# A language-model tower on one core: the products of v and the turned probabilities as one run of twelve heads instead of three groups of four

## The chip, the cores and the metric

The kernel runs on one core of one Trainium2 chip. The metric is the device time of one execution in microseconds (us), lower is better. Three executions of the kernel before took 929.54, 930.39 and 936.58 us; the median is 930.39 us.

A core has a matrix engine (PE, whose weight loads are listed as PEld), a vector engine (DVE), a scalar engine (ACT), GpSimd (POOL), an engine that only starts transfers (SP), and 16 DMA engines. Each runs its own instructions in order and waits for the others at semaphores. PE reads its weights (the stationary operand) and the moving operand from on-chip memory and writes to eight accumulation banks, which DVE and ACT empty.

## What is computed

Token embeddings of 32 sequences of 128 tokens (width 192) pass through a graph mixing step with a layernorm, one attention block with twelve heads of width 64, and a mixture of eight experts of which each token takes two. The change lies in the attention:

```
Q = heads(x @ Wq + bq); K = heads(x @ Wk + bk); V = heads(x @ Wv + bv)
band[n, i] = Q[n] . K[n + i - 32]    (65 diagonals; zero outside)
scores = pad(band, 128 columns)      (the 63 others hold zero)
out = softmax(scores) @ V            (per head)
return heads_joined(out) @ Wo + bo
```

## The kernel before: tiles, stages, order

The program has two blocks, one behind the other. The first does embedding, mixing, attention and routing; the second runs the experts. The change touches the first alone.

The first block runs in steps `s`, one per sequence of 128 tokens. Every engine's instructions are written out by hand, step by step, in a loop over `s`; even and odd steps have different lists, and two sequences (a pair `p`) share the projections. In step `s` PE works on three generations at once:

- For the pair `p + 1`, the next queries and keys: `qk(p + 1, j)`, ten products of 256 columns each (L1112), three units in an even step and three in an odd one.
- For the sequence `s`: `scores(s, 0)` and `scores(s, 1)` (L1136; eight heads, then four; the contraction is over 64 rows) and the values, `values` (L1120). ACT copies the scores out, a DMA writes them to memory with a slant, and another reads the 65 diagonals back (`band_in`). DVE takes the maximum (`maximum`, L824), POOL subtracts it, ACT takes the exponential (`exps`), DVE sums and divides (`normalise`, L833 to L843).
- For the sequence `t = s - 2`: the probabilities are turned, four heads at a time (`turn_prob(t, u)`, L1146, u = 0, 1, 2), into an accumulation bank. They are copied out to `probT` by ACT for u = 0 and 2 and by DVE for u = 1 (`turned`). Then `weigh(t, u)` (L1161) multiplies four heads of v with four heads of `probT`. Its stationary operand is 128 x 64, half the array's columns; even heads write to the lower 64 partitions and odd heads to the upper. ACT copies the result to `oT` in two parts (`o_t(t, 0)` for heads 0 to 7, `o_t(t, 1)` for the rest), and `output(t)` (L1169) multiplies with Wo.

The next pair's x is made on the side: in an odd step DVE makes `x` (`x_parts`, L798 and a copy at L750) behind `normalise`, and PE turns it (`turn_x`, L1101). In an even step PE turns the normalised output of a finished pair for the router (`turn_x2`, L1181).

Queries and keys, values and turnings share three banks in a ring. The order of their units is fixed in `ring_order`, and a unit may start once the unit three places before it has been copied out:

```
if odd:
    row = [u[0], q[0], u[1], v[0], u[2], q[1], v[1], q[2], v[2]]
else:
    row = [u[0], q[0], u[1], q[1], u[2], v[0], q[2]]
```

`weigh` has no place in the ring. It waits for the copy of its own turning, and writes to a bank pair of its own:

```
def weigh(t, u):
    evicted(pe, ("turn", t, u))
    ...
    for h in range(4 * u, 4 * u + 4):
        r = 64 * (h % 2)
        mm = pe.matmul(ps_oT[r:r + 64, h // 2, :], v[:, t % 4, h * HD:(h + 1) * HD], probT[:, h, :], ...)
    if u:
        mm.then_inc(oT_mm, 1)
```

Steps run from 0 to 35. Turnings and `weigh` are in steps 2 to 33; `turn_x` is in the odd steps up to 27. Every few pairs DVE also chooses experts for a batch of tokens (`choose`, at the end of steps 11, 19, 25 and 29 and after). From step 30 on POOL and SP load the experts' output weights.

Of the kernel before, what the change touches and what calls it, by code (L numbers as in the profile page):

```python
# [74 lines left out]
def attention_block(nc, dram, shared):  # L75
# [5 lines left out]
    with ctx:  # L81
# [478 lines left out]
        def _(act):  # L560
# [67 lines left out]
            def o_t(t, half):  # L628
                c0, c1 = ((0, 4), (4, 6))[half]
                act.wait_ge(oT_mm, 2 * t + half + 1)  # L630
                if t:
                    act.wait_ge(attn_mm, t)
                copy(oT[:, c0:c1, :], ps_oT[:, c0:c1, :]).then_inc(oT_ev, 1)

            def x2_t(q):
                act.wait_ge(x2T_mm, q + 1)
                if q:
                    act.wait_ge(logit_mm, q)
                copy(x2T[:].rearrange("p j c s -> p (j c s)"), ps_m[0:DC]).then_inc(x2T_ev, 1)
# [38 lines left out]
            for s in range(LAST_STEP + 1):  # L678
                p, t, odd = s // 2, s - 2, s % 2
                a, q = p + 2, p - 2  # L680
                here, turn, more = s < B, 0 <= t < B, s < B and p + 1 < NP
                if not odd:
# [11 lines left out]
                        qk(p + 1, 1)  # L694
                    if turn:
                        turned(t, 2)
                        o_t(t, 0)
                    if 0 <= q < NP:
                        x2_t(q)
                    if turn:  # L700
                        o_t(t, 1)
                    if s == B:
# [9 lines left out]
                else:  # L712
# [9 lines left out]
                        values(s - 1, 1)  # L722
                    if turn:
                        turned(t, 2)
                        o_t(t, 0)
                    if more:
                        qk(p + 1, 4)
                    if turn:
                        o_t(t, 1)
                    if s == B + 1:  # L730
                        out_high(3)
# [333 lines left out]
        def _(pe):  # L1065
# [153 lines left out]
            for s in range(LAST_STEP + 1):  # L1219
# [3 lines left out]
                if not odd:  # L1223
# [11 lines left out]
                        project(a)  # L1235
                    if turn:
                        turn_prob(t, 1)
                        weigh(t, 0)
                    if more:
                        qk(p + 1, 1)  # L1240
                    if turn:
                        turn_prob(t, 2)
                        weigh(t, 1)
                    if 0 <= q < NP:
                        turn_x2(q, min(a + 1, NP), len([s_ for s_ in PLACE_AT if s_ < s]))
                    if here:
                        values(s, 0)
                    if turn:
                        weigh(t, 2)
                    if more:  # L1250
                        qk(p + 1, 2)
                    if 0 <= q < NP:
# [3 lines left out]
                else:  # L1256
# [9 lines left out]
                        turn_prob(t, 1)  # L1266
                    if here:
                        scores(s, 1)
                    if turn:
                        weigh(t, 0)  # L1270
                    if here:
                        values(s - 1, 1)
                    if turn:
                        turn_prob(t, 2)
                        weigh(t, 1)
                    if more:
                        qk(p + 1, 4)
                    if turn:
                        weigh(t, 2)
                    if here:  # L1280
                        values(s, 0)
                    if more:
# [366 lines left out]
```

## Time and profile before

| what | value |
|---|---|
| median of three executions | 930.39 us |
| the profiled execution | 930.67 us |
| its span, first to last instruction | 928.6 us |
| PE busy | 816.4 us (88%) |
| DVE / ACT / POOL busy | 557.9 / 441.6 / 487.1 us (60 / 48 / 52%) |
| mean granted TensorE clock | 0.954 of full speed |
| first block, up to the last routing | about 0 to 575 us |
| experts | about 600 to 928 us |

The span is what the profile's windows are counted in; 2.07 us of the profiled time lie around it. A timeline row gives the start of a group of equal instructions, the time from its first start to its last end, the engine, the line, the operation and tiles, and how many there are. A matrix product in full float format shows as two records. Because PE is pipelined, the end of one group overlaps the start of the next; what a group costs is the distance from its start to the start of the next.

### The profile page before, as it was taken

What the parts mean: (1) busy time and instruction counts of PE and PEld (TensorE: products, weight loads), DVE (VectorE), ACT (ScalarE), POOL (GpSimd) and SP (SyncE); (2) the same over time, 40 slices, a digit from 0 to 9 for tenths busy, and PEclk for the clock granted to TensorE, in tenths of its full rate; (3) what the DMA queues carried; (4) which work ended last, traced back from release to release, by engine and by line L of the source; (5) the groups of instructions that cost most, each with busy time, mean ns of one, the idle gap of its engine ahead of it and who ended that gap; (6) DMA issues with size and microseconds to landing.
All of it is one profiled execution on the core that took longest, in us unless ns stands there. A gap on an engine that the chain in (4) does not pass through costs nothing. (4 is left out here: it accounts for less than half of the span.)

```text
span 928.6 us, 19651 instructions
## 1 busy us (share of the span) xinstructions
PE 816.4 (88%) x6264; PEld 739.5 (80%) x6264; DVE 557.9 (60%) x1435; ACT 441.6 (48%) x873; POOL 487.1 (52%) x476
## 2 busy tenths in 40 slices
PE   1377999999999999999998762199999999999995
PEld 1276888888888888898887642198999999999995
DVE  1645767766776768776765448345555555555553
ACT  3034555555555555565564522144444444444442
POOL 4364443554357555755344756226666556656653
PEclk9988999999999999999999966599999999999998
DMA  8115545554564656554566770287533333333210
GB/s 195 43 41 142 142 123 156 145 140 113 143 164 121 164 115 157 150 126 120 128 159 127 189 218 21 66 269 204 88 53 52 53 57 51 55 54 54 36 19 1
DMA packets 161773, 103.42 MB, mean 111 GB/s; under 512 B 76663, under 2 KB 148537, under 8 KB 161677
## 3 DMA queue, kind: packets, MB, share of 16 engines
q1 hardware_dynamic: 142125, 75.79, 32.3%
q0 software_dynamic: 18640, 24.02, 13.3%
q10 hardware_dynamic: 912, 2.36, 1.0%
q8 instruction: 57, 0.93, 0.5%
q14 instruction: 39, 0.32, 0.2%
HBM read 52.45 MB, written 51.28 MB: 112 GB/s over the span
## 5 line engine op out<-in xcount | busy, mean ns | idle before, releaser
L1411 POOL DMA_INDIRECT out_rows<-ffn_yw,ffn_pair x71 | 111.9, 1576 | 119.4 <-DMA out_rows<-ffn_yw,ffn_pair 69.2
L1534 PE MATMUL ps_h<-w_in_all,ffn_xT 128*128 (+1 forms) x710 | 144.3, 349 | 0.5 <-issue 0.5
L1534 PEld LDWEIGHTS ps_h<-w_in_all,ffn_xT 128*128 128x128 f32 (+1 forms) x710 | 114.7, 191 | 17.8 <-issue 0.9
L1485 DVE TENSOR_TENSOR ffn_y_part<-ps_y,ffn_out_b 128x192 f32<-128x192 f32 x71 | 25.4, 358 | 131.5 <-PE ps_y L1557 131.5
L1449 ACT ACTIVATE ffn_hT_hi<-ps_hT 128x512 fp32r<-128x512 f32 (+1 forms) x142 | 62.0, 489 | 84.5 <-PE ps_hT L1546 84.5
L1441 ACT ACTIVATE ffn_h<-ps_h 128x768 f32<-128x768 f32 x71 | 57.7, 813 | 80.2 <-PE ps_h L1534 80.2
L419 POOL TENSOR_TENSOR prob<-prob,band_max 128x780 f32<-128x780 f32 x32 | 48.9, 1529 | 87.6 <-DVE band_max L828 87.5
L1557 PE MATMUL ps_y<-w_out,ffn_hT_hi 128*128 x426 | 93.0, 354 | 0.7 <-ACT ffn_hT_hi L1449 0.7
L1399 POOL DMA_INDIRECT ffn_x<-x_rows,ffn_pair x71 | 74.5, 1050 | 35.9 <-issue 20.2
L562 ACT ACTIVATE score<-ps_s 128x1024 f32<-128x1024 f32 x64 | 51.9, 811 | 83.2 <-PE ps_s L1136 83.2
L439 POOL DMA_INDIRECT slots<-entry,pos x64 | 67.6, 1057 | 18.6 <-issue 17.8
L1120 PE MATMUL ps_r<-w_v,xT 128*128 128x384 f32 (+1 forms) x320 | 74.6, 363 | 0.0
L1478 DVE TENSOR_TENSOR ffn_hT_lo<-ps_hT,ffn_hT_hi 128x512 fp32r<-128x512 f32 (+1 forms) x142 | 72.6, 553 | 3.2 <-ACT ffn_hT_hi L1449 1.1
L1557 PEld LDWEIGHTS ps_y<-w_out,ffn_hT_hi 128*128 128x128 f32 x426 | 72.1, 189 | 1.1 <-issue 0.9
L1161 PE MATMUL ps_o<-probT,v 128*64 128x128 f32 x768 | 65.0, 291 | 8.7 <-DVE probT L750 4.4
L1169 PE MATMUL ps_o<-w_o,oT 128*128 128x192 f32 x384 | 71.0, 336 | 0.5 <-ACT oT L562 0.5
L1112 PE MATMUL ps_r<-xT,w_q 128*128 128x256 f32 (+1 forms) x480 | 70.9, 296 | 0.0
L1112 PE MATMUL ps_r<-xT,w_k 128*128 128x256 f32 (+1 forms) x480 | 67.8, 289 | 2.2 <-ACT v L562 1.2
L1146 PE MATMUL ps_r<-ident,prob 128*128 128x128 f32 x384 | 59.7, 279 | 8.7 <-DVE prob L843 7.6
L1112 PEld LDWEIGHTS ps_r<-xT,w_q 128*128 128x128 f32 (+1 forms) x480 | 61.9, 194 | 4.8 <-issue 4.8
L1112 PEld LDWEIGHTS ps_r<-xT,w_k 128*128 128x128 f32 (+1 forms) x480 | 61.2, 191 | 5.2 <-issue 2.4
L1169 PEld LDWEIGHTS ps_o<-w_o,oT 128*128 128x128 f32 x384 | 63.6, 195 | 0.7 <-ACT oT L562 0.7
(181 smaller groups left out, 1689.3 us busy)
## 6 DMA issues: line engine op xcount, KB each, us to landing
shear<-score SPq DMA_DIRECT2D x32, 768.0 KB, 4.4
prob<-shear SPq DMA_DIRECT2D x32, 390.0 KB, 4.0
w_in_all<-w_up SPq DMA_DIRECT2D x7, 1152.0 KB
w_out<-in_wout POOLq DMA_DIRECT2D x8, 576.0 KB, 9.7
up_raw<-in_wi SPq DMA_DIRECT2D x8, 384.0 KB
w_up<-up_hi SPq DMA_DIRECT2D x8, 384.0 KB
w_up<-up_raw SPq DMA_DIRECT2D x8, 384.0 KB
w_up<-up_hi SPq DMA_DIRECT2D x16, 192.0 KB
```

The source lines that it names most:

```text
L439: pool.indirect_dma_start(slots, bass.IndirectOffsetOnAxis(ap=pos[:, c, n:n + 1], axis=0), entry[:, c, n, :], None).then_inc(scattered, 16)
L1112: mm = pe.matmul(bank[:, h * 2 * S:(h + 1) * 2 * S], w_split[m][0:n, cw, c0:c0 + P], xT[p % 3][0:n, cx, :], start=i == 0, stop=i == len(TE ...
L1120: mm = pe.matmul(bank[:, 0:A // 2], xT[p % 3][0:k, cx, j * S:(j + 1) * S], w_v[0:k, cw, half * (A // 2):(half + 1) * (A // 2)], start=i == ...
L1146: mm = pe.transpose(bank[:, (h % 4) * S:(h % 4 + 1) * S], prob[:, t % 3, h], ident[:])
L1161: mm = pe.matmul(ps_oT[r:r + 64, h // 2, :], v[:, t % 4, h * HD:(h + 1) * HD], probT[:, h, :], start=True, stop=True)
L1169: mm = pe.matmul(ps_attn, oT[:, c, :], w_o[:, c, :], start=c == 0, stop=c == AC - 1)
L1399: pool.indirect_dma_start(x[k][:], None, x2_rows, bass.IndirectOffsetOnAxis(ap=token(t), axis=0), bounds_check=T - 1, oob_is_err=False).th ...
L1411: pool.indirect_dma_start(out, bass.IndirectOffsetOnAxis(ap=token(t), axis=0), yw[t % 3][:], None, bounds_check=T - 1, oob_is_err=False, c ...
L1449: act.activation(hT_hi[:, c0:c1, :], ps_hT[:, c0 * P:c1 * P].rearrange("p (c s) -> p c s", s=P), ACT.Copy).then_inc(hT_high, 1)
L1478: dve.tensor_tensor(hT_lo[:, c0:c1, :], ps_hT[:, c0 * P:c1 * P].rearrange("p (c s) -> p c s", s=P), hT_hi[:, c0:c1, :].bitcast(f32), ALU.s ...
L1534: mm = pe.matmul(ps_h[t % 2][:, c0:c1], xT[k][0:n, cx, :], w_in[0:n, bass.ds(e, 1), cw, c0:c1].rearrange("p o f -> p (o f)"), start=i == 0 ...
L1557: mm = pe.matmul(ps_y[:, 0:n], hT[:, c, :], w_out[:, bass.ds(e, 1), c, 0:n].rearrange("p o n -> p (o n)"), start=c == 0 and hT is hT_hi, s ...
```

## The change

In both kinds of step, PE's three calls of `weigh` move to one place behind the third turning. In an even step `weigh(t, 0)` stood behind the second turning and `weigh(t, 1)` behind the third; both move behind `values(s, 0)`, to where `weigh(t, 2)` stands. In an odd step `weigh(t, 0)` stood behind `scores(s, 1)` and `weigh(t, 1)` behind the third turning; both move behind `qk(p + 1, 4)`. The ring's order stays. On ACT, the first copy of the result, `o_t(t, 0)`, moves one place back: behind `x2_t(q)` in an even step and behind `qk(p + 1, 4)` in an odd one. No instruction is added or left out.

```
@@ ACT, even step @@
                         turned(t, 2)
-                        o_t(t, 0)
                     if 0 <= q < NP:
                         x2_t(q)
+                    if turn:
+                        o_t(t, 0)
                     if turn:
                         o_t(t, 1)
@@ ACT, odd step @@
                         turned(t, 2)
-                        o_t(t, 0)
                     if more:
                         qk(p + 1, 4)
                     if turn:
+                        o_t(t, 0)
                         o_t(t, 1)
@@ PE, even step @@
                     if turn:
                         turn_prob(t, 1)
-                        weigh(t, 0)
                     if more:
                         qk(p + 1, 1)
                     if turn:
                         turn_prob(t, 2)
-                        weigh(t, 1)
                     if 0 <= q < NP:
                         turn_x2(q, min(a + 1, NP), len([s_ for s_ in PLACE_AT if s_ < s]))
                     if here:
                         values(s, 0)
                     if turn:
-                        weigh(t, 2)
+                        for u in range(3):
+                            weigh(t, u)
@@ PE, odd step @@
                         turn_prob(t, 1)
                     if here:
                         scores(s, 1)
-                    if turn:
-                        weigh(t, 0)
                     if here:
                         values(s - 1, 1)
                     if turn:
                         turn_prob(t, 2)
-                        weigh(t, 1)
                     if more:
                         qk(p + 1, 4)
                     if turn:
-                        weigh(t, 2)
+                        for u in range(3):
+                            weigh(t, u)
                     if here:
                         values(s, 0)
```

PE's order in an even step (step 4), from the second turning to `output`, stood so before. `ps_r<-ident,prob` is a turning, `ps_o<-probT,v` is `weigh`, `ps_r<-xT,w_q` is `qk`, `ps_m<-ident,x` is `turn_x2`, `ps_r<-w_v,xT` is `values`.

```order
L1146 MATMUL ps_r<-ident,prob 128x128 x4
L1161 MATMUL ps_o<-probT,v 64x128 x4
L1112 MATMUL ps_r<-xT,w_q 128x256 x10
L1146 MATMUL ps_r<-ident,prob 128x128 x4
L1161 MATMUL ps_o<-probT,v 64x128 x4
L1181 MATMUL ps_m<-ident,x 96x128 x4
L1120 MATMUL ps_r<-w_v,xT 128x384 x5
L1161 MATMUL ps_o<-probT,v 64x128 x4
L1112 MATMUL ps_r<-xT,w_q 128x256 x10
L1188 MATMUL ps_m<-w_router,x2T 128x8 x4
```

With the change the same stretch of PE reads as follows (all line numbers of PE are one higher).

```order
L1147 MATMUL ps_r<-ident,prob 128x128 x4
L1113 MATMUL ps_r<-xT,w_q 128x256 x10
L1147 MATMUL ps_r<-ident,prob 128x128 x4
L1182 MATMUL ps_m<-ident,x 96x128 x4
L1121 MATMUL ps_r<-w_v,xT 128x384 x5
L1162 MATMUL ps_o<-probT,v 64x128 x12
L1113 MATMUL ps_r<-xT,w_q 128x256 x10
L1189 MATMUL ps_m<-w_router,x2T 128x8 x4
```

Three groups of four `weigh` have become one of twelve, and two places where they stood between full-width work are closed.

PE's order in an odd step (step 5), from the second turning to `turn_x`, stood so before; `ps_s<-qk_even` is `scores(s, 1)` and `ps_m<-ident,x` here is `turn_x`.

```order
L1146 MATMUL ps_r<-ident,prob 128x128 x4
L1136 MATMUL ps_s<-qk_even 128x128 x4
L1161 MATMUL ps_o<-probT,v 64x128 x4
L1120 MATMUL ps_r<-w_v,xT 128x384 x5
L1146 MATMUL ps_r<-ident,prob 128x128 x4
L1161 MATMUL ps_o<-probT,v 64x128 x4
L1112 MATMUL ps_r<-xT,w_k 128x256 x10
L1161 MATMUL ps_o<-probT,v 64x128 x4
L1120 MATMUL ps_r<-w_v,xT 128x384 x5
L1112 MATMUL ps_r<-xT,w_k 128x256 x10
L1101 MATMUL ps_m<-ident,x 128x128 x4
```

With the change:

```order
L1147 MATMUL ps_r<-ident,prob 128x128 x4
L1137 MATMUL ps_s<-qk_even 128x128 x4
L1121 MATMUL ps_r<-w_v,xT 128x384 x5
L1147 MATMUL ps_r<-ident,prob 128x128 x4
L1113 MATMUL ps_r<-xT,w_k 128x256 x10
L1162 MATMUL ps_o<-probT,v 64x128 x12
L1121 MATMUL ps_r<-w_v,xT 128x384 x5
L1113 MATMUL ps_r<-xT,w_k 128x256 x10
L1102 MATMUL ps_m<-ident,x 128x128 x4
```

Here the first group goes from behind the scores and the second from behind the third turning; both join the third.

## Rows read from the trace of the kernel before

**Rows 1.** Busy time by stretch: length, then PE, PEld, DVE, ACT, POOL; granted clock; DMA share; GB/s.

```profile
300.00:330.00 30.00, 30.00 (x259) 26.77 (x258) 20.77 (x47) 17.16 (x33) 17.47 (x19) 1.00 0.58 146
500.00:530.00 30.00, 24.27 (x198) 20.45 (x197) 16.18 (x44) 14.12 (x25) 18.69 (x19) 0.94 0.88 206
```

**Rows 2.** Groups by line, PE, 85 to 500 us: records | busy, mean ns | idle before.

```profile
L1161 PE MATMUL ps_o<-probT,v 128*64 128x128 f32 x672 | 55.2, 285 | 0.0
```

**Rows 3.** Timeline of PE, even step 16, second turning to router: start, us, what.

```profile
300.92 0.60 PE L1146 MATMUL ps_r<-ident,prob 128*128 128x128 f32 x4
...
304.46 0.64 PE L1181 MATMUL ps_m<-ident,x 128*96 128x128 f32 x4
304.86 1.12 PE L1120 MATMUL ps_r<-w_v,xT 128*128 128x384 f32 x5
305.91 0.66 PE L1161 MATMUL ps_o<-probT,v 128*64 128x128 f32 x8
306.50 1.45 PE L1112 MATMUL ps_r<-xT,w_q 128*128 128x256 f32 x10
307.79 0.96 PE L1188 MATMUL ps_m<-w_router,x2T 96*128 96x8 f32 x8
```

**Rows 4.** Timeline of PE, odd step 17, scores to output.

```profile
310.73 1.16 PE L1136 MATMUL ps_s<-qk_even 64*128 64x128 f32 x16
311.82 0.66 PE L1146 MATMUL ps_r<-ident,prob 128*128 128x128 f32 x4
312.23 1.44 PE L1112 MATMUL ps_r<-xT,w_k 128*128 128x256 f32 x10
313.51 0.60 PE L1146 MATMUL ps_r<-ident,prob 128*128 128x128 f32 x4
314.04 0.72 PE L1136 MATMUL ps_s<-qk_even 64*128 64x128 f32 x8
314.69 0.66 PE L1161 MATMUL ps_o<-probT,v 128*64 128x128 f32 x8
315.27 1.14 PE L1120 MATMUL ps_r<-w_v,xT 128*128 128x384 f32 x5
...
317.38 1.46 PE L1112 MATMUL ps_r<-xT,w_k 128*128 128x256 f32 x10
318.76 0.66 PE L1161 MATMUL ps_o<-probT,v 128*64 128x128 f32 x8
319.35 1.14 PE L1120 MATMUL ps_r<-w_v,xT 128*128 128x384 f32 x5
320.33 1.36 PE L1112 MATMUL ps_r<-xT,w_k 128*128 128x256 f32 x10
321.53 0.60 PE L1101 MATMUL ps_m<-ident,x 128*128 128x128 f32 x4
321.97 2.12 PE L1169 MATMUL ps_o<-w_o,oT 128*128 128x192 f32 x12
```

**Rows 5.** Timeline of PEld, the weight loads of two `qk`; brackets: idle before.

```profile
302.04 1.26 PEld L1112 LDWEIGHTS ps_r<-xT,w_q 128*128 128x128 f32 x10 [0.17 <-issue]
...
312.20 1.26 PEld L1112 LDWEIGHTS ps_r<-xT,w_k 128*128 128x128 f32 x10
```

**Rows 6.** Timeline of DVE: `turned(t, 1)` of step 16; last part of `x_parts` of step 17.

```profile
302.46 0.66 DVE L750 COPY probT<-ps_r 128x512 f32<-128x512 f32 x1
...
320.79 0.36 DVE L750 COPY x<-x 128x128 f32<-128x128 f32 x1
```

**Rows 7.** Timeline, step 12: PE's second turning, and `turned(t, 1)` on DVE.

```profile
240.77 0.60 PE L1146 MATMUL ps_r<-ident,prob 128*128 128x128 f32 x4
...
243.07 0.66 DVE L750 COPY probT<-ps_r 128x512 f32<-128x512 f32 x1
```

**Rows 8.** Timeline of PE, step 28: the third turning, which waits for DVE.

```profile
481.67 0.66 PE L1146 MATMUL ps_r<-ident,prob 128*128 128x128 f32 x4 [1.11 <-DVE qk_odd L750]
```

**Rows 9.** Who waited for whom, whole span: us in total, times, longest us.

```profile
DVE band_max L824 <- DMA prob<-shear: 21.5, 10, 9.0
```

More of the change, by code:

```diff
@@ L696, in _ @@
                         turned(t, 2)
-                        o_t(t, 0)
                     if 0 <= q < NP:
                         x2_t(q)
+                    if turn:
+                        o_t(t, 0)
                     if turn:
@@ L724, in _ @@
                         turned(t, 2)
-                        o_t(t, 0)
                     if more:
@@ L728, in _ @@
                     if turn:
+                        o_t(t, 0)
                         o_t(t, 1)
@@ L1237, in _ @@
                         turn_prob(t, 1)
-                        weigh(t, 0)
                     if more:
@@ L1242, in _ @@
                         turn_prob(t, 2)
-                        weigh(t, 1)
                     if 0 <= q < NP:
@@ L1248, in _ @@
                     if turn:
-                        weigh(t, 2)
+                        for u in range(3):
+                            weigh(t, u)
                     if more:
@@ L1268, in _ @@
                         scores(s, 1)
-                    if turn:
-                        weigh(t, 0)
                     if here:
@@ L1274, in _ @@
                         turn_prob(t, 2)
-                        weigh(t, 1)
                     if more:
@@ L1278, in _ @@
                     if turn:
-                        weigh(t, 2)
+                        for u in range(3):
+                            weigh(t, u)
                     if here:
```

## The prediction

> **What bounds the kernel now.** I read the table of windows first. In the middle of the first block PE is busy for all of 30 us, at the full clock, while DVE, ACT and POOL have 9 to 13 us of idle time each [rows 1]. Then the groups by line for PE from 85 to 500 us: 672 records of `weigh`, 24 in each of 28 steps (2 to 29), and no idle time ahead of any of them [rows 2]. So in these steps the end is set by PE's own list, and what counts is the distance from the start of one group to the start of the next. From step 30 on this no longer holds: between 500 and 530 us PE is busy for 24.27 us of 30 and the DMA engines for 0.88 of the time [rows 1]. There PE waits, and I count a saving on PE at nothing.
>
> Within the dense steps the timeline shows a price that is no wait. Four turnings of 128 columns last 0.41 us until the next group starts when a full-width `qk` follows (311.82 to 312.23), and 0.53 us when the scores follow, which use half the array's rows (313.51 to 314.04) [rows 4]. On PE's weight loads the same thing shows as idle time: the loads of a `qk` behind `weigh` have 0.17 us of it ahead of them, those of a `qk` behind a turning none [rows 5]. So going between half-array and full-array work costs PE something on each side.
>
> **What the change moves, and its price.** PE's instructions stay the same in number and kind; 28 dense steps lose two of three `weigh` groups as separate groups. I rebuild each step from start-to-start distances.
>
> Even step, from the second turning to the router. Before: 300.92 to 307.79, 6.87 us [rows 3]. After, in the new order: second turning ahead of a `qk` 0.41; that `qk` 1.28 (312.23 to 313.51) [rows 4]; third turning ahead of `turn_x2`, a pair that the trace doesn't show, 0.44 as for the turning of x ahead of `output` (321.53 to 321.97) [rows 4]; `turn_x2` 0.40 and values 1.05 [rows 3]; the run of twelve; the last `qk` 1.29 [rows 3]. For the run, four heads (8 records) take 0.59 (305.91 to 306.50) [rows 3]. What eight more records cost inside a run I take from the scores, the other half-array work: 16 records take 1.09 (310.73 to 311.82), 8 take 0.65, difference 0.44 [rows 4]. So 0.59 + 2 x 0.44 = 1.47. Sum: 0.41 + 1.28 + 0.44 + 0.40 + 1.05 + 1.47 + 1.29 = 6.34. Saved: 0.53 us. The unseen turning is bounded by 0.41 and 0.53, the saving by 0.44 and 0.56.
>
> Odd step, from the second turning to the third `qk`. Before: 313.51 to 320.33, 6.82 us. After: turning ahead of scores 0.53; scores 0.65; values 0.98 (319.35 to 320.33); third turning ahead of `qk` 0.41; `qk` ahead of `weigh` 1.38 (317.38 to 318.76); the run 1.47; values 0.98; all from [rows 4]. Sum 6.40. Saved: 0.42 us. Values directly behind scores are not in the trace; at 1.05 [rows 3] in place of 0.98 the saving is 0.35.
>
> A pair of steps saves 0.95 us, between 0.79 and 0.98; fourteen pairs save 13.3, between 11.1 and 13.7.
>
> A rule of the Trainium skill says why a switch costs: "TensorEngine Tiling (Array Packing)", section Tiling Modes, has it that changing the tiling mode, not just the tile, drains TensorE. Rows 5 agree, with 0.17 us of idle weight load at such a place and none elsewhere. The page gives no time, so by it alone the sum has no size.
>
> **What comes closer to a wait.** Four things are now nearer.
>
> First, `values(s, 0)` of an even step reuses the ring bank that `turned(t, 1)` empties on DVE. In step 16 that copy ends at 302.46 + 0.66 = 303.12 [rows 6]. From the second turning to these values PE will need 0.41 + 1.28 + 0.44 + 0.40 = 2.53 us, so they start at 300.92 + 2.53 = 303.45: 0.33 us to spare, no cost. Behind these values stand the run of twelve and everything after it. When DVE has chosen experts just before, it is late: in step 12 the copy ends at 243.07 + 0.66 = 243.73, and PE would be there at 240.77 + 2.53 = 243.30 [rows 7], a wait of 0.43. This is so for steps 12, 20 and 26: 1.3 us.
>
> Second, step 28: its third turning already waits 1.11 us for DVE [rows 8], so PE only comes there earlier. I count its whole saving, 0.5 us, as lost.
>
> Third, `turn_x` of an odd step waits for `x_parts`, which DVE does behind `normalise`; that chain hangs on `scores(s, 1)`, which the change does not move. In step 17 x is ready at 320.79 + 0.36 = 321.15 [rows 6] and PE takes it at 321.53 [rows 4]: 0.38 us to spare against 0.42 saved. That is 0.04 in each of 13 steps, 0.5 us in all. Behind `turn_x` stand `output`, the next values and the next step.
>
> Fourth, the diagonals come back by DMA at their own speed. DVE waited for them ten times over the span, 21.5 us in all, the longest 9.0 [rows 9]. With shorter steps they come later against PE. Where the maximum of an odd step is already waiting, up to the 0.53 of the even step before can be lost again. I take six of the ten in the dense steps at half of that: 6 x 0.27 = 1.6 us. Bounds: 0 and 10 x 0.53 = 5.3.
>
> Costed at nothing: `weigh(t, 0)` and `weigh(t, 1)` come later than before, so the copies that they wait for have more time. ACT's two copies to `oT` now stand together, but `output` still has a `qk` and the router (even) or values, `qk` and `turn_x` (odd) ahead of it, 1.29 us and more [rows 3, 4]. If that cover were gone, the first copy would show on PE for as long as a four-head copy takes. No DMA is issued earlier or later in any queue's order.
>
> Sum: 13.3 - 1.3 - 0.5 - 0.5 - 1.6 = 9.4 us. The profiled execution took 930.67 us, so 921.3; it is 0.28 above the median of the runs, so I forecast **921.0 us**.
>
> **Rivals.**
> *The waits don't appear.* DVE has 9 us of idle time in 30 [rows 1], and its copies may move up with PE. Then 13.3 to 13.7 are kept: 917. For it: 0.33 us of margin at the values; against it: the 0.38 of `x_parts` is a plain chain behind work that does not move.
> *The gain is given back.* The chains through DVE, POOL and the DMA pace the pair, and PE waits at `turn_x` or at the values for most of what it saved. With 5.3 us lost to the DMA and `turn_x` losing all of its 0.42 in 13 steps (5.5), 13.3 - 5.3 - 5.5 - 1.8 = 0.7 are left: 930. Halfway there it is 925.5. For it: the 0.38 us; against it: the idle time of DVE.
> *Nothing changes on PE.* The distances at a switch could be how starts are recorded, made up at the next group: then the 0.12 of a turning is no cost, and the time is 930.4. The step sums speak against it: they are whole stretches, not single gaps. The Trainium skill has a rule for this side too: "TensorE: Matmul & The Clock Gate", section Part 2: What happens when you issue a matmul, says that PE pulls weight loads ahead of running products when they go to the background buffer. By that rule a switch is hidden and the time is this rival's; rows 5 show 0.17 us that was not hidden.
> *Slower.* DVE's copy of the second turning gets late in every even step because its list waits for the diagonals ahead of it. Ten waits of 21.5 us are 2.15 each [rows 9]. At 2.15 later, PE waits 2.15 - 0.33 = 1.82 in each of 14 even steps, 25.5 us, against 13.3 saved: 943. It decides from 0.33 + 0.95 = 1.28 us of lateness per even step. Against it: the latest that I see is step 12, where the copy ends 2.96 us behind the start of the second turning in place of 2.20, 0.76 later [rows 3, 6, 7].
>
> **How the numbers follow.** My forecast (917.5 to 924.5) has 0.55; no waits 0.17; given back 0.19; nothing 0.04; slower 0.05. About 1% (9.3 us: 921.1 and 939.7) is what a measurement of this kernel can tell from no change. My forecast lies on that line, so a little over half of its chance counts as faster: 0.29 + 0.17 = 0.46. Slower is 0.05, the rest, 0.49, is same. The range runs from 914.5 (no waits, and 2.5 us from the tail that I counted at nothing) to 929.0, inside the case where the gain is given back; it leaves out about 0.15. My forecast's own range is 917.5 to 924.5.
>
> **What the changed profile would show.** Right: a pair of steps in the dense stretch, from one even scores group to the next, shorter by 0.8 to 1.0 us; the run of 24 records at about 1.5 us; the idle 0.17 of PEld gone ahead of the even step's first `qk`; small waits of PE for DVE at `turn_x` and, behind a choice of experts, at the values; 500 to 575 us the same length, only earlier. Wrong: the run of 24 at 3 x 0.59 = 1.77 us (then a switch costs nothing), `turn_x` waiting 0.3 us or more in most odd steps, or a longer stretch from 500 us on.

## The result and the profile after

The changed kernel took 921.55 us (median of eleven runs; the kernel before took 934.7 beside it, also eleven runs). The ratio is 0.9876, with a 95% interval from 0.9847 to 0.9905: faster by 1.2%, and the interval does not include 1. Run side by side, the kernel before was slower than the 930.39 us on which the prediction was made, so the comparison goes by the ratio: 0.9876 x 930.39 = 918.9 us, where 921.0 was forecast. The profiled execution took 920.9 us with a span of 918.8, in place of 928.6.

PE's own list first. The timeline of PE in step 16, from the second turning to the router (answers to [rows 3]); columns as there.

```profile
297.02 0.60 PE L1147 MATMUL ps_r<-ident,prob 128*128 128x128 f32 x4
297.38 1.44 PE L1113 MATMUL ps_r<-xT,w_q 128*128 128x256 f32 x10
298.66 0.60 PE L1147 MATMUL ps_r<-ident,prob 128*128 128x128 f32 x4
299.10 0.60 PE L1182 MATMUL ps_m<-ident,x 128*96 128x128 f32 x4
299.46 1.12 PE L1121 MATMUL ps_r<-w_v,xT 128*128 128x384 f32 x5
300.51 1.53 PE L1162 MATMUL ps_o<-probT,v 128*64 128x128 f32 x24
301.97 1.47 PE L1113 MATMUL ps_r<-xT,w_q 128*128 128x256 f32 x10
303.27 0.96 PE L1189 MATMUL ps_m<-w_router,x2T 96*128 96x8 f32 x8
```

From 297.02 to 303.27 are 6.25 us, in place of 6.87. The run of 24 records lasts from 300.51 to 301.97, 1.46 us. Then step 17, from the second turning to `output` (answers to [rows 4]).

```profile
309.00 0.60 PE L1147 MATMUL ps_r<-ident,prob 128*128 128x128 f32 x4
...
310.18 1.14 PE L1121 MATMUL ps_r<-w_v,xT 128*128 128x384 f32 x5
311.16 0.60 PE L1147 MATMUL ps_r<-ident,prob 128*128 128x128 f32 x4
311.52 1.44 PE L1113 MATMUL ps_r<-xT,w_k 128*128 128x256 f32 x10
...
315.33 1.36 PE L1113 MATMUL ps_r<-xT,w_k 128*128 128x256 f32 x10
317.38 0.66 PE L1102 MATMUL ps_m<-ident,x 128*128 128x128 f32 x4 [0.70 <-DVE x L751]
```

From 309.00 to 315.33 are 6.33 us, in place of 6.82. But then `turn_x` waits 0.70 us for DVE: this odd step gives back what it had saved, and more.

The weight loads of the even step (timeline of PEld, answers to [rows 5]): the first `qk` has no idle time ahead of it any more. What is left of such idle time stands on both sides of the run.

```profile
297.36 1.26 PEld L1113 LDWEIGHTS ps_r<-xT,w_q 128*128 128x128 f32 x10
...
300.51 1.29 PEld L1162 LDWEIGHTS ps_o<-probT,v 128*64 128x64 f32 x24 [0.25 <-issue]
301.97 1.26 PEld L1113 LDWEIGHTS ps_r<-xT,w_q 128*128 128x128 f32 x10 [0.17 <-issue]
```

The same 672 records of `weigh` now count 42.9 us of busy time in place of 55.2 (groups by line, PE, 85 to 500 us; answers to [rows 2]).

```profile
L1162 PE MATMUL ps_o<-probT,v 128*64 128x128 f32 x672 | 42.9, 277 | 0.0
```

Whole steps show what reaches the end. The starts of the first scores group of steps 9, 10 and 11 before (timeline of PE):

```profile
190.99 1.16 PE L1136 MATMUL ps_s<-qk_even 64*128 64x128 f32 x16
...
205.14 1.16 PE L1136 MATMUL ps_s<-qk_odd 64*128 64x128 f32 x16
...
220.78 1.16 PE L1136 MATMUL ps_s<-qk_odd 64*128 64x128 f32 x16
```

And of steps 9 to 13 after:

```profile
189.91 1.16 PE L1137 MATMUL ps_s<-qk_even 64*128 64x128 f32 x16
203.59 1.16 PE L1137 MATMUL ps_s<-qk_odd 64*128 64x128 f32 x16
218.60 1.16 PE L1137 MATMUL ps_s<-qk_odd 64*128 64x128 f32 x16
232.28 1.16 PE L1137 MATMUL ps_s<-qk_even 64*128 64x128 f32 x16
247.88 1.16 PE L1137 MATMUL ps_s<-qk_even 64*128 64x128 f32 x16
```

An odd step went from 14.15 to 13.68 us, an even one from 15.64 to 15.01 (15.02 in most), a pair from 29.79 to 28.69: 1.10 us less. The last step shown, step 12, takes 15.60: there DVE chose experts just before, and PE waits at the values (timeline of PE, answers to [rows 7]):

```profile
241.12 1.14 PE L1121 MATMUL ps_r<-w_v,xT 128*128 128x384 f32 x5 [0.34 <-DVE probT L751]
```

All that PE waited for in the span from 85 to 500 us (waits: us in total, times, longest; the second line answers to [rows 8]):

```profile
PE ps_m L1102 <- DVE x L751: 5.0, 4, 3.5
PE ps_r L1147 <- DVE qk_odd L751: 2.2, 1, 2.2
PE ps_r L1121 <- DVE probT L751: 0.9, 3, 0.3
PE ps_s L1137 <- ACT score L562: 0.6, 1, 0.6
```

The 3.5 of the first line is in step 1, where the kernel before waits as long. The other three waits at `turn_x`, 1.5 us together, are new, as are the three at the values. The 2.2 at the third turning are in step 29, not in step 28, where the kernel before waited 1.11 (timeline of PE):

```profile
486.96 1.11 PE L1147 MATMUL ps_r<-ident,prob 128*128 128x128 f32 x4 [2.15 <-DVE qk_odd L751]
```

Step 28 has no such wait now and takes 13.09 us in place of 14.71; step 29 takes 17.03 in place of 13.72. Together they are 1.69 us longer. In both kernels DVE's maximum of that step had waited for the diagonals, 2.23 us before and 4.36 after.

Two windows, one in the dense steps and one behind them (answers to [rows 1]):

```profile
285.00:315.00 30.00, 29.55 (x262) 27.31 (x261) 21.71 (x49) 17.31 (x33) 17.90 (x20) 1.00 0.61 144
500.00:530.00 30.00, 22.99 (x193) 20.01 (x191) 16.50 (x40) 15.02 (x27) 23.58 (x23) 0.91 0.82 187
```

DVE's waits for the diagonals (answers to [rows 9]) are 24.9 us in eleven over the whole span, in place of 21.5 in ten. Most of that lies in the tail. In the dense steps (85 to 470 us) they are these, first before, then after:

```profile
DVE band_max L824 <- DMA prob<-shear: 1.6, 4, 0.7
DVE band_max L825 <- DMA prob<-shear: 4.8, 7, 1.2
```

PE is no longer busy for the whole of the first window: the missing 0.45 us is a wait at `turn_x`. In the second it still waits for a quarter of the time, beside DMA engines that are busy for 0.82 of it. The sum over the span is this. I call the dense part the time from the first scores group of step 2 to that of step 28. It went from 387.7 to 377.6 us, 10.1 less. The way to step 2 was 2.3 us longer (89.0 in place of 86.7), and everything behind step 28 was 2.0 shorter: -10.1 + 2.3 - 2.0 = -9.8, the difference of the spans.

### The profile page after: what moved, and what is told of

It is laid out like the page before. It is cut to its first block and busy times, and to the rows that moved or that the text cites. A ratio compares the mean times of both kernels' runs of the same rounds, so it can differ in the third digit from the quotient of the medians.

```text
span 918.8 us, 19651 instructions
## 1 busy us (share of the span) xinstructions
PE 803.2 (87%) x6264; PEld 743.1 (81%) x6264; DVE 556.7 (61%) x1435; ACT 435.8 (47%) x873; POOL 490.4 (53%) x476
## 5 line engine op out<-in xcount | busy, mean ns | idle before, releaser
L1121 PEld LDWEIGHTS ps_r<-w_v,xT 128*128 128x128 f32 (+1 forms) x320 | 54.9, 193 | 6.6 <-issue 2.7
```

The lines of the kernel that those rows point to most:

```text
L1121: mm = pe.matmul(bank[:, 0:A // 2], xT[p % 3][0:k, cx, j * S:(j + 1) * S], w_v[0:k, cw, half * (A // 2):(half + 1) * (A // 2)], start=i == ...
```

## Experiments

The theory was the prediction's: a visit of a half-array group between full-width groups costs PE a fixed time, whichever group it is and wherever it stands. Rivals: the gain is the order of ACT's copies; it comes from where `weigh` stands relative to the copies that it waits for; or the group size by itself is what counts. The second question was where the rest of the gain goes. In all tables the ratio is to the kernel before, run beside each.

| kernel | median us | ratio (95%) | even / odd step | dense part |
|---|---|---|---|---|
| before | 934.5 to 935.5 | 1 | 15.64 / 14.16 | 387.7 |
| the change | 921.55 | 0.9876 (0.9847 to 0.9905) | 15.02 / 13.68 | 377.6 |
| e1_even_only | 924.9 | 0.9900 (0.9871 to 0.9930) | 15.02 / 14.18 | 381.8 |
| e2_odd_only | 926.56 | 0.9915 (0.9882 to 0.9948) | 15.64 / 13.67 | 381.9 |
| e3_pe_only | 924.24 | 0.9899 (0.9864 to 0.9934) | 15.02 / 13.68 | 377.3 |
| e4_two_groups | 928.79 | 0.9955 (0.9929 to 0.9980) | 15.28 / 14.00 | 382.2 |
| e12_run_behind_third | 923.54 | 0.9876 (0.9833 to 0.9918) | 14.96 / 13.76 to 13.88 | 377.9 |
| e5_wide_three | 947.69 | 1.0146 (1.0111 to 1.0180) | 16.04 / 14.68 | 399.9 |
| e6_wide_one | 947.79 | 1.0138 (1.0111 to 1.0165) | 16.04 / 14.69 | 401.6 |
| e7_x_first | 913.81 | 0.9776 (0.9745 to 0.9807) | 15.02 / 13.68 | 376.0 |
| e10_before_x_first | 929.83 | 0.9952 (0.9929 to 0.9975) | 15.64 / 14.16 | 388.6 |
| e8_choose_even | 917.17 | 0.9816 (0.9785 to 0.9846) | 15.02 / 13.68 | 374.4 |
| e9_choose_dense | 916.02 | 0.9799 (0.9766 to 0.9832) | 15.02 / 13.68 | 374.4 |
| e11_loads_later | 906.98 | 0.9716 (0.9669 to 0.9763) | 15.02 / 13.68 | 374.4 |

Steps are undisturbed ones, from one first scores group to the next; the dense part is that of the profiled execution.

**One half of the change alone.** The edits of the even step, and those of the odd step, each on the kernel before. PE's edits are shown, first of the even, then of the odd step; ACT's copy moves as in the change.

```diff
                         turn_prob(t, 1)
-                        weigh(t, 0)
...
                         turn_prob(t, 2)
-                        weigh(t, 1)
...
                     if turn:
-                        weigh(t, 2)
+                        for u in range(3):
+                            weigh(t, u)
```

```diff
                         scores(s, 1)
-                    if turn:
-                        weigh(t, 0)
...
                         turn_prob(t, 2)
-                        weigh(t, 1)
...
                     if turn:
-                        weigh(t, 2)
+                        for u in range(3):
+                            weigh(t, u)
```

> Only the even steps (and ACT's order in them) are as in the changed kernel; odd steps are as before. The theory that each passage between half-array and full-width work costs PE time: an undisturbed even step falls from 15.64 to 15.02 us, odd steps stay at 14.16; over 14 even steps 8.7 us, less about 2 us of waits behind the choice of experts, so 6 to 8 us under the kernel before. The theory that the gain comes from the copies having more time: PE's distances stay as they are, no wait of 0.1 us or more is there to be removed in undisturbed steps, so nothing is gained in them and the time is within 2 us of before.

> Only the odd steps are as in the changed kernel. Theory of the passages: an undisturbed odd step falls from 14.16 to 13.68 us, even steps stay at 15.64; 14 x 0.48 = 6.7 us, less 1 to 2 us of waits at the turning of x, so 4 to 6 us under the kernel before. Theory of the copies' time: within 2 us of before.

The first scores groups of steps 9, 10 and 11 with the even step changed (timeline of PE):

```profile
190.04 1.16 PE L1137 MATMUL ps_s<-qk_even 64*128 64x128 f32 x16
204.22 1.16 PE L1137 MATMUL ps_s<-qk_odd 64*128 64x128 f32 x16
219.24 1.16 PE L1137 MATMUL ps_s<-qk_odd 64*128 64x128 f32 x16
```

The odd step keeps 14.18 and the even one has 15.02; with the odd step changed it is the other way round, 13.67 and 15.64 (table). In undisturbed steps each half works on its own step only. The dense parts are 5.9 and 5.8 us shorter; the two together gave 10.1, so 1.6 us of their sum is lost when both are there. The first kernel has the waits at the values (0.9 us in three) and one odd step, 23, that is 0.33 us long (14.51); the second has one new wait at `turn_x`; the change has three at each. By the ratios the two kernels gained 9.3 and 7.9 us, more than their dense parts and more than the 6 to 8 and 4 to 6 expected; the rest lies in the start and the tail, and its cause was not looked for.

**ACT's copies back.** The change with `o_t(t, 0)` where the kernel before has it:

```diff
                         turned(t, 2)
+                        o_t(t, 0)
...
                     if turn:
-                        o_t(t, 0)
                         o_t(t, 1)
```

> PE's order as in the changed kernel, ACT's as before. If ACT's move is only there so that ACT does not sit in front of work that PE needs earlier, this shows what it is worth: in odd steps ACT now holds the copy of the query unit 4 behind the first copy of the result, in even steps the copy for the router. I expect PE's steps as in the changed kernel (15.02 and 13.68), since the values behind and the router have over 1 us to spare, and a time within 2 us of the changed kernel. If ACT's move carries part of the gain, it is 3 us or more slower than that.

Undisturbed steps and the dense part are those of the change (377.3 against 377.6), so ACT's move is no part of what PE gains there. The time is 2.7 us above that of the change, between the two expectations; the intervals of the ratios overlap, so this difference is not shown.

**Two groups in place of one or three.** `weigh(t, 0)` and `weigh(t, 1)` directly behind the third turning, `weigh(t, 2)` where it stood; ACT as before:

```diff
                         turn_prob(t, 2)
+                        weigh(t, 0)
+                        weigh(t, 1)
...
                     if turn:
-                        for u in range(3):
-                            weigh(t, u)
+                        weigh(t, 2)
```

> Two groups in place of three: the first four heads join the second four behind the third turning, the last four stay where they were; ACT as before. Theory of the passages: one group's two passages fall away in an even step (about 0.34 us), and in an odd step those between scores and values are exchanged for one (0.13), so 15.30 and 14.03 us, 0.47 a pair, 6.6 us in 14 pairs, less 1 to 2 us of waits: 4.5 to 6 us under before, about half of the full change. Theory of the copies' time: nothing, within 2 us of before.

The even step has 15.28 us and the odd one 14.00. So going from three groups to two brings 0.36 of the 0.62 us in the even step and 0.16 of the 0.48 in the odd one, and going from two to one brings the other 0.26 and 0.32. In the odd step the group that goes first stood behind the scores, which are half-array work too; there was one passage less to save with it. The dense part is 5.5 us shorter. The profiled span was 928.6, as before: what was gained up to step 28 was lost behind it in this one execution, where PE is not the bound (below). It was 1.9 us slower than the median of its kernel.

**The run in another place.** The run of twelve directly behind the third turning, in both steps:

```diff
                         turn_prob(t, 2)
+                        for u in range(3):
+                            weigh(t, u)
...
-                    if turn:
-                        for u in range(3):
-                            weigh(t, u)
```

> The changed kernel, with the run of twelve directly behind the third turning in both kinds of step. The number of passages is the same. Theory of the passages: undisturbed steps stay at 15.02 and 13.68 within 0.1 us and the time is within 2 us of the changed kernel, since ACT's copy of the third turning (about 1.3 us behind that turning's start) is there before the last four heads (about 1.6 us behind it). If the run needs the work between the third turning and itself as cover for that copy, each step grows by the wait, 0.2 us or more, 6 us in all.

The even step came out at 14.96 and the odd one between 13.76 and 13.88, where 15.02 and 13.68 stood in the expectation; the pair is 28.72 to 28.84 in place of 28.70, the dense part 377.9, and the ratio that of the change. The place is not what the gain hangs on; one run is. The small shift between even and odd steps, in the odd one up to 0.2 us, I did not foresee.

**The same groups at full width.** To take the switching away and keep the grouping, `weigh` was given two heads' v as a stationary operand of 128 columns, so that its products use the whole array (half of each result overwrites the other head's, so the output is not the attention's). Once with three groups, as in the kernel before, once with one run, as in the change:

```diff
-                    r = 64 * (h % 2)
-                    mm = pe.matmul(ps_oT[r:r + 64, h // 2, :], v[:, t % 4, h * HD:(h + 1) * HD], probT[:, h, :],
+                    mm = pe.matmul(ps_oT[:, h // 2, :], v[:, t % 4, (h // 2) * P:(h // 2 + 1) * P], probT[:, h, :],
```

> The order of before, but each product of v and turned probabilities takes two heads' v as its stationary operand, so it uses the full width of the array like its neighbours (half of what it writes is not wanted, so the result is not the reference's). Four heads then cost 8 records one behind the other, about 0.87 us in place of 0.59. Theory of the passages: no passage is left at these groups, so three groups or one makes no difference: this kernel's steps are equal to those of the next one within 0.1 us, near 16.1 (even) and 14.7 us (odd), and both kernels' times are within 3 us of each other. Theory of the copies' time (or of any effect of the order itself): this one is 8 to 10 us slower than the next, as without the wide operand.

> The changed kernel's order with the same wide operand (half of what it writes is not wanted, so the result is not the reference's). Theory of the passages: steps as in the wide kernel with three groups, 16.1 and 14.7 us, time within 3 us of it. Theory of the order itself: 8 to 10 us under the wide kernel with three groups.

The first scores groups of steps 9, 10 and 11 with three wide groups (timeline of PE):

```profile
197.60 1.16 PE L1136 MATMUL ps_s<-qk_even 64*128 64x128 f32 x16
212.28 1.16 PE L1136 MATMUL ps_s<-qk_odd 64*128 64x128 f32 x16
228.32 1.16 PE L1136 MATMUL ps_s<-qk_odd 64*128 64x128 f32 x16
```

and with one wide run:

```profile
195.33 1.16 PE L1137 MATMUL ps_s<-qk_even 64*128 64x128 f32 x16
210.02 1.16 PE L1137 MATMUL ps_s<-qk_odd 64*128 64x128 f32 x16
226.06 1.16 PE L1137 MATMUL ps_s<-qk_odd 64*128 64x128 f32 x16
```

Odd 14.68 and 14.69, even 16.04 and 16.04. At full width the grouping is worth nothing, and no weight load of `weigh` or of what follows it has idle time of PE's own ahead of it. This shows the cause: the gain is the passages between half-array and full-array work, not the grouping as such. It also isolates the cost of the new order. One wide run gains nothing on PE but has the three waits at the values (0.9 us), and its dense part is 1.7 us longer than with three groups. The wide groups are dearer by themselves, so both kernels are slower than the one before.

**The wait at `turn_x`.** DVE makes x ahead of `normalise(s - 1)` in an odd step, in the changed kernel (e7) and in the kernel before (e10):

```diff
                         turned(t, 1)
-                    normalise(s - 1)
                     if a < NP:
                         x_parts(a)
+                    normalise(s - 1)
```

> The changed kernel, and in odd steps DVE makes x ahead of dividing the probabilities, in the 1.3 us that it waits there for ACT. If the turning of x waits because x stands behind that division, the three or four waits of 0.4 to 0.7 us at the turning of x go away, odd steps are 13.68 us throughout (13.97 with a ranking), and the dense steps take 1.5 to 2 us less than with the change alone; nothing else gets late, since the division's result is needed 5 us later. If the waits come from elsewhere (x's statistics), they stay.

> The kernel before, with x made ahead of dividing the probabilities on DVE, as the only edit. It separates the change from the wait at the turning of x. The wait of 3.5 us at the turning of x in step 1 goes away and step 1 falls from 16.3 to about 11.8 us; the steps from 2 on stay at 15.64 and 14.16, since there the turning of x did not wait before (0.38 us to spare). So about 4.5 us under before, and the change on top of it (the kernel with both, measured at 0.9776 of before) is worth 1.6 to 1.8%. If x's place costs something in the dense steps before too, they get shorter as well.

All waits at `turn_x` from step 1 on are gone, and the odd steps of the dense part have 13.68 us (steps 13, 21 and 27, which took 14.37 to 14.44 before the change, 13.89 to 13.97). The dense part is 1.6 us shorter. That was wanted; the other part of the gain I had sized too low: step 1, whose wait of 3.5 us stood in the kernel before too, went from 16.26 to 11.71 us; 0.75 of this came back in step 2, which went from 14.84 to 15.59. In the kernel before the edit is worth that start and hardly anything behind it: the dense part is 388.6, against 387.7, of which step 2 has 1.06 us more, and the ratio is 0.9952. With x first, the change is worth about 0.9776 / 0.9952 = 0.982 (these two were not run side by side).

**The wait at the values.** On top of e7, the choice of experts moved from the end of an odd step into the even step before it, behind the logits: everywhere up to the last but one (e8), or only in the dense steps (e9, with 13 in place of 15).

```diff
-CHOOSE_AT = {2 * q1 + 3: b for b, (q0, q1) in enumerate(BATCHES)}
+CHOOSE_AT = {2 * q1 + (2 if q1 < 15 else 3): b for b, (q0, q1) in enumerate(BATCHES)}
...
                         take_logits(q)
+                    if s in CHOOSE_AT:
+                        choose(CHOOSE_AT[s])
```

> As the last kernel, and DVE chooses experts in the even step, where it waits 1.9 us for PE's output, and not at the end of the odd step behind it (the choices of steps 11, 19, 25 and 29 move to 10, 18, 24 and 28). If the waits at the values of steps 12, 20 and 26 and at the third turning of step 28 come from the choice standing ahead of the maximum, even steps are 15.02 us throughout and 1.6 us are gained in the dense steps, some 2 us more at step 28 to 30. If the choice now makes the next odd step's maximum, and with it the subtraction and the exponential, late, odd steps 11, 19 and 25 grow by up to 0.8 us and most of it is given back.

> The changed kernel with x first, and the choices of steps 11, 19 and 25 moved to the even step ahead; those from step 29 on stay where they were, since moving that one lengthened steps 28 to 30 in the earlier run. Even steps 15.02 throughout, 1.6 us fewer in the dense steps than with x first alone, and steps 28 to 33 as there: about 2 us under the kernel with x first. If steps 28 to 33 differ from run to run for another reason (the weights' loads), they may be 5 us longer here too, and the edit shows only in the dense steps.

The three long even steps are gone (15.02 throughout) and the dense part is 374.4 us in both, 1.6 shorter than in e7, as expected. The times did not follow: 917.17 beside 913.81 for e7, run side by side, with intervals of the ratios that overlap, and 916.02 for e9, run at another time. From the first scores group of step 28 to the end of the last output these two took 89.7 and 88.8 us in their profiled execution, e7 84.4. What the dense part gained was lost in the tail. The 2 us that e8 was to gain at steps 28 to 30 did not come, since step 28 took 16.83 us there and 13.16 in e7; and since e9, which leaves that choice in its place, has the long tail too, the choice does not explain it.

**The tail.** That stretch took 85.8 us before, 85.7 with the change, and between 84.4 and 90.1 in e1, e2, e3, e4, e7, e8, e9, e10 and e12, although most of them do the same work in it. Late in it stand the diagonals of the last sequence. In e9, DVE waits for them like this (timeline of DVE), SP starts their write and their read like this, and POOL the last three of seven loads of the experts' weights (timelines of SP and POOL); the first four loads start from 500.03:

```profile
532.78 0.97 DVE L825 TENSOR_REDUCE band_max<-prob 128x12 f32<-128x780 f32 x1 [9.34 <-DMA prob<-shear]
```

```profile
505.79 0.52 SPq L272 DMA_DIRECT2D shear<-score  x1
...
521.10 0.36 SPq L281 DMA_DIRECT2D prob<-shear  x1
```

```profile
517.13 2.59 POOL L461 DMA_DIRECT2D w_out<-in_wout  x3
```

From the start of the write to the maximum are 27.0 us, with seven weight loads started shortly ahead of the write and ahead of the read. In e7, on which the expectation below rests, they are 26.3. The last experiment moves three of these loads, on top of e9, from step 31 (`s == B - 1`) to step 32, behind POOL's subtraction of the last maximum.

```diff
                     if s == B:
                         subtract_max(s - 1)
+                        for e in range(4, NE - 1):
+                            load_out(e)
                         load_out(NE - 1)
...
-                    if s == B - 1:
-                        for e in range(4, NE - 1):
-                            load_out(e)
```

> As the last one, and the loads of the experts' output weights 4 to 6 are issued in step 32 behind the last subtraction of the maximum, not in step 31. In the profile with x first the last diagonals were written from 502.8, read from 517.2 and there at 529.1 us, 26 us in place of the usual 9 to 12, while seven loads ran. If these loads hold them up, the last maximum comes 5 to 8 us earlier and so does the end, unless the weights are then late for the experts. If only the first four loads do, it is within 2 us of the last kernel.

The same three views of this kernel; its first four loads start from 498.36:

```profile
522.42 0.97 DVE L824 TENSOR_REDUCE band_max<-prob 128x12 f32<-128x780 f32 x1 [5.08 <-DMA prob<-shear]
```

```profile
505.05 0.52 SPq L272 DMA_DIRECT2D shear<-score  x1
...
517.26 0.36 SPq L281 DMA_DIRECT2D prob<-shear  x1
```

```profile
525.13 3.44 POOL L461 DMA_DIRECT2D w_out<-in_wout  x4
```

From the start of the write to the maximum are now 17.4 us, from the read to the maximum 5.2 in place of 11.7. From step 28 on the maximum comes 9.1 us earlier, more than expected, and the stretch takes 79.3 us in place of 88.8. The dense part is still 374.4, and the time is 906.98 us, 9 less than e9 beside it. This is the fastest of all (0.9716 of the kernel before, 0.9669 to 0.9763). What is shown is that the tail hangs on when these loads start. POOL's own time for starting them (2.6 us) is hardly the reason, since in e9 POOL waits 7.2 us for the last maximum, and DVE's wait ends with the diagonals' transfer. That points to the transfers, which was not tested apart; why the tail was longer in e2, e3, e4, e8, e9 and e10 than in the others, with the loads in the same place, was not tried.

## Why the prediction was right, point by point

**What bounds the kernel.** Right. In undisturbed dense steps what was taken from PE's list came out of the step, as the halves show: e1 and e2 each moved their own kind of step and not the other.

**The even step, 0.53 us.** It saved 0.62. The mechanism was right and two terms were too large. I had priced the turning ahead of a `qk` at 0.41 from a row where that turning followed the scores [rows 4]; with full-width work on both sides it takes 0.36 (297.02 to 297.38). So the row that I had taken for a turning without a passage contained one. The trace of before had the right row two steps on: in step 18 a turning behind a full-width product and ahead of a `qk` takes 0.35 (326.93 to 327.28). The same holds for `turn_x2`: 0.36 behind a turning (299.10 to 299.46), where the row behind `weigh` had given 0.40 [rows 3]. The third turning ahead of `turn_x2`, which no row showed, took the assumed 0.44. The run took 1.46, against 1.47.

**The odd step, 0.42 us.** It saved 0.48, for the same reason: the third turning ahead of `qk` took 0.36. Values directly behind scores took 0.98 (310.18 to 311.16), as chosen.

**The pair, 0.95 between 0.79 and 0.98.** Measured 1.10, above the range, since both bounds carried the same 0.41 and 0.40. Thirteen pairs from step 2 to step 28 would have saved 14.3 us.

The rule of the Trainium skill on which I leant ("TensorEngine Tiling (Array Packing)", section Tiling Modes: a change of the tiling mode drains TensorE) agrees with the two kernels at full width, which change no mode at `weigh` and gain nothing; that the cost is a drain no run here shows. The price, which the page does not give, is 0.62 us for two visits here, 0.31 each on average.

**The values behind a choice, 0.43 in three steps.** Right in place and mechanism. PE waited 0.34, 0.33 and 0.25 there, and these steps took 15.60, 15.61 and 15.52 in place of 15.02; 1.6 us went, where 1.3 was forecast. It is more because PE gets to these values earlier than the 2.53 us that I had counted: 2.43 behind the second turning in step 10 (209.42 to 211.85), 3.01 in step 12 (238.11 to 241.12). e8 and e9 took the wait away and the three steps shrank to 15.02.

**Step 28, its saving lost.** Not so. Step 28 lost its wait and became 1.62 us shorter; step 29 got a wait of 2.15 and became 3.31 longer; step 30 became 2.87 shorter, so that the three together are 1.18 shorter. These lengths vary more than that between the other kernels (step 28 takes between 13.16 and 16.83 us in e1 to e12), so nothing is to be read from the sum.

**`turn_x` 0.04 in 13 steps, and the diagonals 1.6.** The sum of these two, 2.1, is what was lost in odd steps: steps 15, 17, 21 and 23 fell short of the 0.48 by 2.09 us together. That the sums agree is luck. In an undisturbed odd step `turn_x` does not wait at all, while in steps 15, 17 and 23 it waits 0.45, 0.70 and 0.39. And of the ten waits for the diagonals I had put six into the dense steps, where four were; there are seven now, and they grew from 1.6 to 4.8 us.

The step that failed is that `x_parts` hangs on a chain that does not move, and that the diagonals are a loss beside it. They are one chain: DVE takes the maximum when the diagonals are there, POOL subtracts it, ACT takes the exponential, DVE divides, and only then makes x. The odd steps that fell short are those in which the maximum waited. The waits were 0.68, 0.92, 0.45 and 0.61 us in steps 15, 17, 21 and 23, and these steps are 0.65, 0.90, 0.15 and 0.60 longer than undisturbed ones (step 21 has a choice ahead of it, and is held against the 13.97 of step 13). The other three waits, in steps 10, 27 and 28, lengthened no odd step. First an undisturbed step, step 9 after the change, which starts at 189.91 (timeline of DVE; the last row answers to the second of [rows 6]):

```profile
190.91 0.93 DVE L825 TENSOR_REDUCE band_max<-prob 128x12 f32<-128x780 f32 x1
...
196.47 0.17 DVE L836 SCALAR_TENSOR_TENSOR denom<-e_zero,band_sum 128x12 f32<-128x12 f32 x1
...
199.79 0.23 DVE L751 COPY x<-x 128x128 f32<-128x128 f32 x1
```

Then the same in step 17, which starts at 306.21 and waits 0.70 us at `turn_x`:

```profile
308.21 0.97 DVE L825 TENSOR_REDUCE band_max<-prob 128x12 f32<-128x780 f32 x1 [0.92 <-DMA prob<-shear]
...
313.00 0.77 DVE L836 SCALAR_TENSOR_TENSOR denom<-e_zero,band_sum 128x12 f32<-128x12 f32 x1
...
317.10 0.23 DVE L751 COPY x<-x 128x128 f32<-128x128 f32 x1
```

and what POOL ran beside it (timeline of POOL):

```profile
312.74 1.00 POOL L390 TENSOR_TENSOR part<-part,seg_pos 128x384 f32<-128x384 f32 x1
```

In step 9 the maximum starts 1.00 us into the step and x is ready 200.02 - 189.91 = 10.11 us into it; in step 17 it is 2.00 and 317.33 - 306.21 = 11.12. Before the change x was ready in step 17 at 321.15 - 310.73 = 10.42 [rows 4, 6], with `denom` at 1.04; had it stayed at 10.42 in undisturbed steps, PE would have waited there, since it takes x at 10.32 now. Of the 1.01 between the two steps of after, 0.23 are a later start of the division, 0.60 the one small instruction `denom`, and 0.18 the product behind it. In step 17 `denom` starts while POOL's `part` runs and ends when that ends (313.77 and 313.74); in step 9, where POOL's list is not held up by a late maximum, `part` ended 0.07 us ahead of it. The Trainium skill has a rule for this in "SBUF — State Buffer", section SBUF: two separate sides: DVE and GpSimd share one port pair, and a GpSimd instruction, or one of DVE with two inputs in SBUF, holds it from its start to its end. These rows agree; no run here tested it by itself.

That the chain reaches PE only through x is shown by e7: there steps 15, 17 and 23 wait for the diagonals as well (0.50, 0.73 and 0.54 us), yet with x ahead of the division they take 13.67 to 13.68 us.

**The rest at nothing.** Step 2 saved only 0.09 of its 0.62, so 0.53 is missing there; why was not looked for. For the dense part: 14.3 - 1.6 - 2.1 - 0.5 = 10.1. The tail, which I counted at nothing, gave 2.0 and the start took 2.3; both vary by as much between kernels that are alike there.

**The rivals.** "Nothing changes on PE" fell with the run at 1.46 us in place of 1.77, and with the steps. "The gain is given back" happened in part, 4.2 of 14.3 us, at the places named. "The waits don't appear" did not happen; the time came near it because the gross gain was larger. "Slower" needed DVE late in every even step; it was late in three. On sizes: 9.4 us were forecast, and the ratio gives 0.0124 x 930.39 = 11.5. That the forecast came this near is in part luck: the gross gain was too small and the losses too small as well. I had put the forecast on the 1% line with 0.49 for the same and 0.46 for faster; it fell just beyond that line.

## What to carry to other kernels

Where PE is the bound, put products that use half the array next to each other: here each group that stood between full-width work cost 0.31 us that no idle column of PE showed, only the distance from start to start and the idle time of the weight loads. Price such a move from rows in which both neighbours are what they will be, since a row with the wrong neighbour already holds the cost that you want to find. Then look for the next wait: here small ones took nearly 30% of the gain in the dense steps, and moving two pieces of DVE's work took three quarters of that back.

## What the runs showed of the hardware that I had not expected

A group of `weigh` between full-width groups costs about 0.31 us more than the same records inside a run; one beside the scores, of the other half-array form, only 0.16 (e4), though the two forms differ. There one passage was saved in place of two.

A small DVE instruction (`denom`) takes 0.17 us at its shortest. In the undisturbed odd steps before, it took 1.02 to 1.04: in step 9 it starts at 197.55, 0.01 us behind a POOL instruction (197.54 to 198.56), and ends at 198.59. After the change it starts in the same step at 196.47, 0.01 ahead of the same POOL instruction, and takes 0.17. A shift of 0.02 us between two lists went with 0.17 in place of 1.04 us for this instruction, so a chain that no edit touches can change its length.

A write and a read of 65 diagonals took 27.0 us with seven weight loads started ahead of the read and 17.4 with four. Starting three loads later gave 9 us, where the whole change gave 11.5.
